# Two row sums of the second sweep moved into the first, over 16 blocks turned on chip

**Profile.** How to read it: one execution, slowest core, us unless ns; L and a number is a source line. 1 busy time by engine, 2 the same in 40 slices (tenths; PEclk the granted TensorE clock), 3 DMA queues, 4 the chain that set the end, 5 groups by cost and what they waited for, 6 DMA issues and landing times.

```text
span 1417.5 us, 13704 instructions
## 1 busy us (share of the span) xinstructions
PE 1362.7 (96%) x5728; PEld 539.9 (38%) x5728; DVE 499.5 (35%) x734; ACT 438.6 (31%) x341; POOL 50.6 (4%) x55
## 2 busy tenths in 40 slices
PE   7987899999999998999999999999999999999997
PEld 5332343333333333444334444333333344434443
DVE  4997798542322222110011010232112533123334
ACT  1110122102244465555466555445563000000000
POOL 0000000010100000000000000000000000000001
PEclk8999899999999999999999999999999999999999
DMA  9999999999998855777667776477768577769893
GB/s 380 409 421 421 421 420 373 342 421 421 421 368 315 301 190 201 274 265 270 233 225 280 276 287 237 175 267 252 284 219 332 212 276 266 280 227 402 344 398 136
DMA packets 65404, 433.91 MB, mean 306 GB/s; under 512 B 12224, under 2 KB 12608, under 8 KB 12736
## 3 DMA queue, kind: packets, MB, share of 16 engines
q1 hardware_dynamic: 60064, 431.73, 80.0%
q10 hardware_dynamic: 5280, 1.31, 0.4%
HBM read 431.71 MB, written 1.31 MB: 305 GB/s over the span
## 4 chain that ended last, share of the span: by engine, by line
PE 84%; DMA 9%; DVE 6%; issue 1%; POOL 1%; SPq 0%; POOLq 0%; DVEq 0%
PE acc L539 37%; PE acc_next L528 24%; PE acc_next L539 15%; DMA slot<-in_A_natural 6%; PE nat L562 3%; DVE rowsums_then_x3T L672 2%; DMA slot<-in_A_transposed 2%; PE nat L564 1%; PE nat L570 1%; POOL row_rstd L460 1%; PE acc_next L513 1%; PE transposed L513 0%; PE nat L480 0%; PE transposed L549 0%; DMA par_sb<-in_par 0%
## 5 line engine op out<-in xcount | busy, mean ns | idle before, releaser
L539 PE MATMUL acc<-slot,features 128*64 128x512 f32 x2648 | 617.2, 606 | 28.8 <-DMA slot<-in_A_natural 18.9
L444 ACT ACTIVATE slot<-slot 128x2048 f32<-128x2048 f32 x180 | 342.1, 1908 | 426.4 <-DMA slot<-in_A_transposed 183.3
L528 PE MATMUL acc_next<-slot,features 128*128 128x512 f32 x792 | 344.7, 594 | 0.0
L539 PEld LDWEIGHTS acc<-slot,features 128*64 128x64 f32 x2648 | 184.5, 139 | 400.7 <-issue 335.3
L539 PE MATMUL acc_next<-slot,features 128*64 128x512 f32 x1008 | 237.2, 596 | 0.0
L528 PEld LDWEIGHTS acc_next<-slot,features 128*128 128x128 f32 x792 | 148.8, 190 | 186.7 <-issue 185.9
L672 DVE TENSOR_REDUCE rowsums_then_x3T<-slot 128x4 f32<-128x2048 f32 x85 | 191.2, 2282 | 28.7 <-DMA slot<-in_A_natural 28.1
L683 DVE TENSOR_TENSOR acc_sb<-acc,partial 128x512 f32<-128x512 f32 x45 | 31.1, 692 | 447.4 <-PE acc_next L528 280.8
L539 PEld LDWEIGHTS acc_next<-slot,features 128*64 128x64 f32 x1008 | 71.3, 137 | 141.7 <-issue 139.9
L685 DVE COPY acc_sb<-acc 128x512 f32<-128x512 f32 x25 | 17.2, 690 | 244.0 <-PE acc L539 244.0
L460 POOL TENSOR_TENSOR row_rstd<-row_square_sum,minus_half 128x4 f32<-128x4 f32 x50 | 50.3, 1007 | 1363.5 <-DVE row_square_sum L594 1363.5
(11 more groups left out here) (73 smaller groups left out, 405.1 us busy)
## 6 DMA issues: line engine op xcount, KB each, us to landing
slot<-in_A_transposed SPq DMA_DIRECT2D x315, 1024.0 KB, 5.0
slot<-in_A_natural SPq DMA_DIRECT2D x85, 1024.0 KB, 13.7
diagonal<-in_A_transposed SPq DMA_DIRECT2D x10, 1024.0 KB, 15.9
out<-features ACTq DMA_DIRECT2D x10, 128.0 KB, 7.7
diagonal<-in_x SPq DMA_DIRECT2D x1, 1024.0 KB, 5.1
diagonal<-in_x SPq DMA_DIRECT2D x1, 256.0 KB, 5.5
weights_sb<-in_weights SPq DMA_DIRECT2D x2, 112.0 KB, 4.9
vectors_sb<-in_vecs SPq DMA_DIRECT2D x1, 160.0 KB, 4.5
```

Source lines behind the costliest of these rows:

```text
L444: nc.scalar.activation(slot_sb[bufs[dst]["slot"]][:], source[:], ACT.Square).then_inc(squares_done, 1)
L528: last = nc.tensor.matmul(bank[:], feats[:, st["J"] * TC + q, low:low + 2, :].rearrange("p b d -> p (b d)"), a[:, q, :], start=NEXT in fir ...
L539: last = nc.tensor.matmul(bank[half, :], x_op[:, st["J"] * TC + q, :], a[:, q, :], start=part in first and q < 2, stop=ends_here and q >= 2)
```

**Timings so far.**

| | before |
|---|---|
| time, median of 3 runs | 1419.9 us (1417.82 to 1422.83) |
| span of the profiled execution | 1417.5 us |
| TensorE matmul busy | 1362.7 us (96%) |
| VectorE busy | 499.5 us (35%) |
| ScalarE busy | 438.6 us (31%) |
| read from HBM | 431.71 MB, 305 GB/s over the span |
| DMA queue of the block loads | 80.0% of 16 engines |
| in the chain that ended last | TensorE 84%, DMA 9%, VectorE 6% |

**Reference program.**

```python
def _L0_gnn_ref(ego_embeddings, adj, W_u, diag_u, par_u, W_i, diag_i, par_i, ln_gamma, ln_beta):
    ...
    u = par_u[0] * par_u[1] * (diag_u[:, None] * ego_u @ W_u) + ego_u
    i = par_i[0] * par_i[1] * (diag_i[:, None] * ego_i @ W_i) + ego_i
    e = jnp.concatenate([u, i], axis=0)
    h = adj @ (adj.T @ e)
    ...
    out = (h - mu) * jax.lax.rsqrt(var + LN_EPS) * ln_gamma + ln_beta + res

def _L1_gnn_ref(x, A, left_weights, W0, b0, W1, b1, W2, b2):
    w = left_weights * A          # called with A = left_weights = adj
    for W, b in ((W0, b0), (W1, b1), (W2, b2)):
        x = w @ x
        x = x @ W.T + b

def _L2_gnn_ref(t, x, A):
    Ax = A @ x
    outer = R_CONST * jnp.sum(x * Ax, axis=1, keepdims=True)
    return F_CONST - B_CONST * x - outer

def _L3_gnn_ref(features, adj, W):
    neigh = jnp.matmul(adj, features)
    deg = jnp.sum(adj, axis=1, keepdims=True) + 1.0
    neigh = neigh / deg
    ...
    return jnp.matmul(data, W.T)   # data = [features, neigh]

x = _layernorm(x + _L0_gnn_ref(x, adj, ...), axis=-1)
x = _layernorm(x + _L1_gnn_ref(x, adj, adj, ...), axis=-1)
x = _layernorm(x + _L2_gnn_ref(L2_gnn_t, x, adj), axis=-1)
x = _layernorm(x + _L3_gnn_ref(x, adj, L3_gnn_W), axis=-1)
```

**Patch.** Rows 0 and 1 of sweep 1 lose their turn in that sweep. The transposed blocks (0, 1 to 9) and (1, 3 to 9), 16 in all, are loaded in sweep 0 into the homes of the diagonal blocks 2 to 9. Each is turned for its use in sweep 0, and later used as it is for the sum of row 0 or 1 of sweep 1, in the accumulator banks of NEXT, which sweep 0 leaves free. Behind sweep 0 come the four blocks that are left of these two rows. The diagonal blocks are loaded in sweep 1 (0 and 1 just ahead of it) and no longer turned. Block (1, 0) isn't used for the partner sum of sweep 2 any more, so sweep 2 loads it and takes it as a step of its own. x also comes in transposed, the program for the dense layer has no transposes and no copies of x transposed, the small inputs come through ScalarE's queue, ScalarE copies x, and the steps of sweep 0 wait for the parts of the dense result that they use. Turned rows go through three banks instead of four.

```diff
-EARLY = (5, 6, 7, 8, 9)
-EARLY_LOADS = {(4, 3): 5, (5, 3): 6, (6, 5): 7, (7, 5): 8, (8, 5): 9}
-KEPT_LOADS = {(0, 3): 0, (0, 4): 1, (0, 6): 2, (1, 1): 3, (1, 4): 4, (2, 3): 5, (3, 3): 6, (4, 3): 7, (5, 3): 8, (6, 3): 9}
+FUSED = {0: range(1, NC), 1: range(3, NC)}
+HELD_HOMES = range(2, NC)
+DENSE = [(0, 8), (8, 16), (16, 20), (20, 28), (28, 36), (36, 40)]
...
+            if i in FUSED:
+                continue
...
+        if s == 2:
+            js = js + [j for j in FUSED if i in FUSED and j < i]
...
-    early = {}
+    held = []
+    def hold(i, j):
+        home = HELD_HOMES[len(held) % len(HELD_HOMES)]
+        earlier = [q for q, h in enumerate(held) if h["home"] == home]
+        held.append(dict(home=home, I=i, J=j, loads=len(earlier) + 1, before=earlier[-1] if earlier else None))
+        issue.append(("held", len(held) - 1))
+        return len(held) - 1
+    def sum_early(q):
+        held[q]["last"] = len(steps)
+        add(1, held[q]["I"], held[q]["I"], held[q]["J"], THIS, "held", held=q)
+    waiting = []
     for k, i, js, _ in blocks_of(0):
-        turned = [i] + ([0] if i in EARLY else [])
-        natural = [j for j in js if j not in turned]
-        waiting = []
-        for at, j in enumerate(natural):
-            buf = load(0, i, j)
-            if (k, at) in KEPT_LOADS:
-                issue.append(("kept", KEPT_LOADS[k, at]))
-            if (k, at) in EARLY_LOADS:
-                col = EARLY_LOADS[k, at]
-                early[col] = load(1, 0, col)
-            add(0, k, i, j, THIS, "slot", buf)
-            if at in (1, 4) and turned:
-                j = turned.pop(0)
-                turns.append(dict(I=j, J=i, buf=None if j == i else early[i]))
-                turn = len(turns) - 1
-                turns[turn]["step"] = len(steps)
-                add(0, k, i, j, TURN, "kept" if j == i else "slot", turns[turn]["buf"], turn)
-                waiting.append((at + 2, j, turn))
-            if waiting and waiting[0][0] == at:
-                _, j, turn = waiting.pop(0)
-                add(0, k, i, j, THIS, "turned", turn=turn)
+        fused = [r for r in FUSED if i in FUSED[r]]
+        mine = []
+        for at, j in enumerate(j for j in js if j not in fused):
+            if at % 2 == 0 and at // 2 < len(fused):
+                mine.append(hold(fused[at // 2], i))
+            add(0, k, i, j, THIS, "slot", load(0, i, j))
+            if at == 2:
+                for q in waiting:
+                    sum_early(q)
+                waiting = []
+            if at in (2, 4) and at // 2 - 1 < len(fused):
+                q = mine[at // 2 - 1]
+                turns.append(dict(I=held[q]["I"], J=i, held=q, step=len(steps)))
+                add(0, k, i, held[q]["I"], TURN, "held", held=q, turn=len(turns) - 1)
+            if at in (4, 6) and at // 2 - 2 < len(fused):
+                q = mine[at // 2 - 2]
+                turn = next(t for t in range(len(turns)) if turns[t]["held"] == q)
+                add(0, k, i, held[q]["I"], THIS, "turned", turn=turn)
+                waiting.append(q)
+    for r in FUSED:
+        for j in range(NC):
+            if j not in FUSED[r]:
+                if j == r:
+                    issue.append(("kept", r))
+                    add(1, r, r, j, THIS, "kept")
+                else:
+                    add(1, r, r, j, THIS, "slot", load(1, r, j))
+    for q in waiting:
+        sum_early(q)
...
-                if s == 1 and i == 0 and j in early:
-                    own = early[j]
-                else:
-                    own = None if kept else load(s, i, j)
+                if kept and s == 1:
+                    issue.append(("kept", i))
+                own = None if kept else load(s, i, j)
...
-        xT_sb = partial[0:D, :, :].rearrange("p c n -> p (c n)")
+        xT_sb = partial[:, 0:NC // 2, :].rearrange("p c n -> p (c n)")
...
-        turn_banks = [acc_next[0], acc_next[1], tr[0], tr[1]]
+        turn_banks = [tr[0][:], tr[1][:], nat[1][:].rearrange("p a t d -> p (a t d)")]
...
+        kept_loads = [sum(h["home"] == k for h in held) + 1 for k in range(NC)]
+        def dense_pieces(t0, t1):
+            cut = BLOCK // D
+            return [(t0, cut), (cut, t1)] if t0 < cut < t1 else [(t0, t1)]
         def x_tiles(first, end):
             part, rows = x_parts[first >= BLOCK // D]
             return part[:, first - rows.start:end - rows.start, :]
         dense_banks = [acc[0][:], acc[1][:], nat[0][:].rearrange("p a t d -> p (a t d)"),
-                       nat[1][:].rearrange("p a t d -> p (a t d)"), acc_next[0][:]]
+                       nat[1][:].rearrange("p a t d -> p (a t d)"), tr[0][:], tr[1][:]]
+        def acc_of(n):
+            return acc_next[n - NC] if n - NC in FUSED else acc[n % 2]
+        def nat_of(n):
+            return 0 if n < NC else n % 2
         block = ctx.enter_context(nc.Block())
...
+            sp.dma_start(w_sb[:], weights).then_inc(dense_loaded, 16)
+            sp.dma_start(xT_sb, xT).then_inc(dense_loaded, 16)
             for part, rows in x_parts:
                 sp.dma_start(part, x[:, rows, :]).then_inc(x_loaded, 16)
-            sp.dma_start(eye_sb[:], eye).then_inc(inputs_loaded, 16)
-            sp.dma_start(w_sb[0:D], weights).then_inc(inputs_loaded, 16)
-            sp.dma_start(w_sb[D:P], weights).then_inc(inputs_loaded, 16)
-            sp.dma_start(v_sb[:], vecs).then_inc(inputs_loaded, 16)
-            sp.dma_start(dg_sb[:], diag).then_inc(inputs_loaded, 16)
-            sp.dma_start(par_sb[:], par).then_inc(inputs_loaded, 16)
             for what, k in issue:
+                if what == "held":
+                    h = held[k]
+                    if h["before"] is not None:
+                        sp.wait_ge(steps_done, held[h["before"]]["last"] + 1)
+                    elif h["home"] >= NC - 2:
+                        sp.wait_ge(x_copied, 2)
+                        sp.wait_ge(e_ready, len(DENSE))
+                    sp.dma_start(diag_sb[h["home"]][:], At[h["I"], h["J"]]).then_inc(diag_loaded[h["home"]], 16)
+                    continue
                 if what == "kept":
-                    if k >= NC - 2:
-                        sp.wait_ge(e_ready, NT // 8)
+                    if k in HELD_HOMES:
...
+                        sp.wait_ge(steps_done, max(h["last"] for h in held if h["home"] == k) + 1)
                     sp.dma_start(diag_sb[k][:], At[k, k]).then_inc(diag_loaded[k], 16)
...
-            for g in range(NT // 8):
-                for h in range(2):
-                    act.wait_ge(x_transposed, 2 * g + h + 1)
-                    nc.scalar.copy(xT_sb[:, (2 * g + h) * C:(2 * g + h + 1) * C], turn_banks[(2 * g + h) % 4][0:D, :]).then_inc(xT_copied, 1)
+            act.dma_start(dg_sb[:], diag).then_inc(small_loaded, 16)
+            act.dma_start(par_sb[:], par).then_inc(small_loaded, 16)
+            act.dma_start(eye_sb[:], eye).then_inc(small_loaded, 16)
+            act.dma_start(v_sb[:], vecs).then_inc(small_loaded, 16)
+            act.wait_ge(x_loaded, 32)
+            for part, rows in x_parts:
+                nc.scalar.copy(feat[X_BUF][:, rows, :], part).then_inc(x_copied, 1)
...
-                    nc.scalar.activation(turned_sb[t % 2][:, r, :], turn_banks[r][:], ACT.Copy,
+                    nc.scalar.activation(turned_sb[t % 2][:, r, :], turn_banks[(t * TC + r) % 3], ACT.Copy,
                                          accum_out=rowsum[:, turns[t]["J"], tile:tile + 1]).then_inc(turn_row_copied, 1)
...
-            pe.wait_ge(inputs_loaded, 16 * N_INPUTS)
-            pe.wait_ge(x_loaded, 32)
-            for c in range(NC):
-                if c >= 4:
-                    pe.wait_ge(xT_copied, c - 3)
-                for q in range(TC):
-                    last = nc.tensor.transpose(turn_banks[c % 4][0:D, q * P:(q + 1) * P], x_tiles(c * TC + q, c * TC + q + 1)[:, 0, :], eye_sb[:])
-                last.then_inc(x_transposed, 1)
-            for g in range(NT // 8):
-                pe.wait_ge(xT_copied, 2 * g + 2)
-                for q in range(8):
-                    t = 8 * g + q
+            pe.wait_ge(dense_loaded, 32)
+            for g, (t0, t1) in enumerate(DENSE):
+                for t in range(t0, t1):
                     w = W_USER if t < USERS // P else W_ITEM
-                    last = nc.tensor.matmul(dense_banks[g][:, q * D:(q + 1) * D], xT_sb[:, t * P:(t + 1) * P],
-                                            w_sb[0:D, w, :], start=True, stop=True)
+                    half = slice(0, D) if t < NT // 2 else slice(D, P)
+                    at = t % (NT // 2) * P
+                    last = nc.tensor.matmul(dense_banks[g][:, (t - t0) * D:(t - t0 + 1) * D], xT_sb[half, at:at + P],
+                                            w_sb[half, w, :], start=True, stop=True)
                 last.then_inc(dense_done, 1)
-            pe.wait_ge(e_ready, NT // 8)
+            pe.wait_ge(small_loaded, 16 * N_SMALL)
```

(87 more changed lines are left out.)

12 lines of the change are left out of this document (3 added, 9 removed).

**Outcome.** Change in run time: -1.5%.

| | before | after |
|---|---|---|
| time, median of 4 runs | 1421.4 us (1417.8 to 1422.9) | 1397.9 us (1396.9 to 1399.3) |
| span of the profiled execution | 1417.5 us | 1394.8 us |

The ratio after to before is 0.9845, with a 95% interval of 0.9827 to 0.9863: about 22 us faster. In the two profiled executions it is 22.7 us.

A forecast was written before the change was run, and what follows sets the result against it. It took sweep 0 to be bound by loads and later sweeps by TensorE. Rows 0 and 1 of sweep 1 gain 30.7 us, load waits cost 2.5 and a sweep 2 step 1.7: net -26.5, so 1393 us (1384 to 1405).

The forecast's parts named there:

- the reason given: Sweep 0 is bound by loads; 16 sums of sweep 1 (27.7 us of TensorE) take blocks it holds, 14 inside it.
- rows 0 and 1 of sweep 1 end 30.7 us earlier: After sweep 0 at 266 us, six steps and two projections (10.4 + 1.2) end these rows at 277.6 against 308.3.
- lost 4.2 us again behind them: Behind rows 0 and 1 of sweep 1: +2.5 us in its rows 2 and 3, +1.7 for a step in sweep 2.
- the loads stay the bound of sweep 0 and it ends at 266 us: Sweep 0: 100 loads of 2.55 us behind 8 us of inputs end at 263, TensorE 3 us later.
- rows 2 and 3 of sweep 1 wait 2.5 us for loads: Sweep 1: sums of 21.4 and 23.1 us on 25.5 of loads cost 2.5 us beyond what the slots buffer.
- TensorE begins at about 11 us: Start of sweep 0: without x's transposes and the wait for everything dense, TensorE begins at about 11 us.
- the one more step in sweep 2 costs 1.7 us: Sweep 2: block (1, 0) becomes a step of its own, +1.7 us.
- The way to the slow side, 1425 us: Sweep 0 row ends: VectorE's wait for TensorE leaves slots unreleased, loads stop 3 us a row; 1425 us, chance of slower 0.03.

**Why the forecast of the time held, and which of its steps missed.**

The measured time is 1397.9 us against 1421.4 before (ratio 0.9845, 0.9827 to 0.9863). The forecast was 1393 (1384 to 1405), with a gain of 26.5 us where 22 to 23 were measured. The direction held, and so did the reason given: the kernel before waits for loads in sweep 0, and TensorE work of sweep 1 fits beside them. Several terms of the sum did not hold, and one mechanism was missing.

That the total came so close is partly luck, as its errors cancel. The forecast had rows 0 and 1 of sweep 1 end 30.7 us earlier and lost 4.2 us again behind them. Measured, they end 19.0 us earlier (289.9 instead of 308.9), and another 3.7 us are gained behind them. Two slips are in the 30.7: it starts from 308.3 where the forecast itself had read 308.9, and the time before contains the first step of row 2, which the 277.6 us set against it leave out.

**The main cause of the gain.** Up to row 4 of sweep 1 a stream of 1 MB blocks, 2.49 us each (421 GB/s), sets the earliest time at which the work can be done. Before, TensorE waited 18.9 us for it in sweep 0 and then worked nearly without a wait through rows 0 and 1 of sweep 1. The change moved sums from there into sweep 0, took six loads out of the way and ended a slowdown of the stream. The projection behind row 4 comes 22.7 us earlier (353.8 instead of 376.5 us), and what follows takes 1041.0 us in both traces. Reckoned from the loads, the 22.7 us have two parts:

- Six loads fewer stand ahead of that point: 134 instead of 140. The diagonal blocks 5 to 9 were loaded in sweep 0 and are now loaded in rows 5 to 9 of sweep 1, where TensorE is the bound, and one more natural block is replaced by a turned one. 6 x 2.49 = 14.9 us. What the loads allow falls from 366.2 us (an estimate: 341.4 behind row 3, and 24.8 for TensorE's row 4) to 351.5, by 14.7 us. Putting six loads of 1 MB back into the first rows of the changed kernel, with no work added to any engine, moved the projection to 366.2 us, 12.4 us later, and the time to 1410.7 us, 12.8 us more.
- The kernel before stood 10.3 us above what its 131 loads up to row 3 allow (351.7 instead of 341.4 us), the changed one stands 2.3 us above it behind row 4 (353.8 instead of 351.5). That is 8.0 us. Before, the rate fell to 359 GB/s between 220 and 260 us, while five blocks turned early waited in the slots for sweep 1, and it was still 375 from 271 to 290 us; without those blocks and their turns the kernel before loaded at 421 GB/s between 220 and 260 us and ended sweep 0 7 us earlier. The changed kernel has its held blocks in the homes of diagonals instead and keeps 421 GB/s. The new start is in this part too: with the old start put back, the changed kernel's projection comes 4.6 us later.

**The moved sums** are what lets TensorE follow the loads so closely. They are 16 steps of 1.73 us, 27.7 us of TensorE where they stood, in a stretch in which TensorE was busy for 38.35 of 39.2 us. In their new place they are nearly free: with all 16 left out, the projection behind row 4 came 2.3 us earlier, and the median time was 1395.2, 2.7 us lower. By this account it takes both, fewer loads ahead of that point and TensorE's work done by then. No run has the new order of loads with the sums in their old place, so their share by themselves is not measured.

**That the loads stay the bound of sweep 0 and it ends at 266 us.** This step missed by 9.7 us; it ended at 275.7. TensorE's row was estimated at 25.2 us and took 25.8: 12 steps of 1.75, two turns of 2.07 instead of 1.9, 0.6 for the projection. The loads were put at 25.5 us a row, from 411 GB/s, and took 24.9. The 411 was a mean over a stretch at 421 and one at 359; a mean over two regimes is no price for either. So the order of the two was the other way round than forecast: from 99 us on TensorE never waited for a load in sweep 0, and the loads ran ahead into sweep 1.

**That rows 2 and 3 of sweep 1 wait 2.5 us for loads.** This did not show: from 286.8 us to row 4 TensorE waited for no load. It is the other side of the same error, since the loads had run ahead. Before, TensorE had waited 1.6 us for loads in these rows. From the end of the projections of rows 0 and 1 to the end of sweep 1 it now takes 213.6 us instead of 217.3: those waits are gone, and so is one block step (below).

**That TensorE begins at about 11 us.** It began its block steps at 23.8 us, 6 us earlier than before and not 19. All 80 records of the dense layer stand ahead of the first step in TensorE's program, from 7.3 to 23.9 us, and the forecast had not counted that work. The forecast gave this no price, and rightly for the kernel before: the new start alone there changed the time by a ratio of 1.0002 (0.9981 to 1.0022). In the changed kernel, however, putting the old start back gives 1403.4 us, 5.5 us more, since TensorE and not the loads was the later one there. The forecast took the loads for the later one in both.

**That the one more step in sweep 2 costs 1.7 us.** This showed in the row that has the step: row 1 of sweep 2 took 32.1 us instead of 30.4. But the same change takes a step of 1.7 us out of sweep 1, the partner sum over block (1, 0), and the forecast did not count that. The step only changes its place. Sweeps 2 to 6 as a whole took 891.3 us in both traces, but such a stretch varies by more than a step: the changed kernel and the one without the early sums have the same program behind row 4 of sweep 1 and take 1041.0 and 1037.4 us for it.

**The way to the slow side, 1425 us**, in which VectorE's in-order wait at the ends of rows leaves slots unreleased, did not come: the rate stood at 421 GB/s over all of sweep 0. Its row sums took 2.28 us each, less than a load. Rows 0 and 1 of sweep 1 ending together cost TensorE almost nothing either: behind them it waited for VectorE once, 0.45 us at row 2's projection.

What stays open: whether the fall to 359 GB/s in the kernel before is owed to the slots alone or also to the five turns, since the run without early blocks took both away. The changed kernel speaks for the slots: it turns 16 blocks in sweep 0, holds none of them in a slot, and loads at 421 GB/s throughout. That is not a proof, as more than this differs between the two.

**What to carry to other kernels.**

When a stretch is paced by a steady stream of loads, count the loads ahead of a mark behind which another engine is the bound, and multiply by the time of one at full rate. A load that can go behind the mark is worth up to its full time even when the total number stays (six of them 12.4 of 14.9 us here), and work put beside the stream is nearly free up to that floor. Count TensorE's own work up to the mark as well, as the later of the two sets the time. Take the price of a load from slices at full rate and look separately at those below it; what is missing there is a second gain, with a cause of its own.

**What the runs showed of the hardware.**

In the load-paced stretches the rate stood at 419 to 423 GB/s, whatever the engines did beside it. The Trainium skill (DMA: Bandwidth & Descriptors, Bandwidth) puts the fabric's ceiling at 435 GB/s and a transfer of 16 MB, issued from GpSimd, at 425; the trace agrees with the order of it, at 421 for a stream of 1 MB blocks.

The same section says that for transfers from HBM the HBM side binds at about 358 GB/s, which it derives for two cores that share a stack. With the one core that works here, the measurement is 421 GB/s over 252 us, and that decides for this case.

A turn (16 records of transposes) took 2.07 us in the changed kernel's sweep 0, where it goes through three banks, and 1.89 before through four (1.02 and 0.87). Between 40 and 275 us the weight loads of the turns waited 2.8 us in 14 pieces for ScalarE's copies out of the three banks; with four they had no such wait. A turn is dearer than a block step of 1.73 us.
